# Two engines share the evictions of a graph attention in another way, and its loop bodies grow from two heads to four

## The edit

Of each group's eight chunks, ScalarE now scales those numbered 1, 2, 4, 5 and 7, in place in PSUM, and VectorE adds each of them into the group's sum by one operation that reads PSUM. VectorE scales chunk 0 by one operation with the inverse broadcast, and handles chunks 3 and 6 as it did odd chunks, in four operations. The buffers for scaled chunks in SBUF and their three additions go. VectorE's eviction of a chunk stands one step later than before. The loop bodies of all engines hold four heads (128 units, 8 bodies) where they held two.

```diff
-    BODY_UNITS = 2 * HEAD_UNITS
+    BODY_UNITS = H * HEAD_UNITS
+    BODIES = B
+    GROUPS = H * NQ
...
-    assert EVICT_LAG == 2 and O_RING == 4 and NCH % 2 == 0 and NCH // 2 == 4
+    BY_SCALAR = (1, 2, 4, 5, 7)
+    assert EVICT_LAG + 1 < O_RING and 0 not in BY_SCALAR
...
-        scaled = [sb(f"scaled{i}", [P, NCH // 2, QT, DH], F32) for i in range(2)]
...
-                hold(sp, summed, 2 + NQ * (H * b + h) + g + 1, sp_held)
+                hold(sp, evicted, O_RING + NCH * (NQ * (H * b + h) + g + 1), sp_held)
...
-                    pe.wait_ge(qk_loaded[hh], 8 * DMA * (it + 1))
+                    pe.wait_ge(qk_loaded[hh % 2], 8 * DMA * (H // 2 * it + hh // 2 + 1))
...
-                pe.wait_ge((even_evicted, odd_evicted)[u % 2], BODY_UNITS // 2 * it + u // 2 + 1)
+                pe.wait_ge(evicted, BODY_UNITS * it + u + 1)
...
-            with pe.Fori(0, PAIR_COUNT - 1) as it:
+            with pe.Fori(0, BODIES - 1) as it:
                 for u in range(BODY_UNITS):
                     products(it, u)
                     scores(it, u + AHEAD + 1)
...
-            def evict_even(it, u):
-                group, j = u // NCH, u % NCH
+            def scale(it, u):
                 act.wait_ge(inverse_ready, BODY_UNITS * it + u + 1)
-                if j == 0:
-                    act.wait_ge(summed, GROUPS * it + group + 1)
                 for t in range(QT):
-                    last = nc.scalar.activation(scaled[group % 2][:, j // 2, t, :], o_ps[u % O_RING][:, t, 0:DH],
-                                                ACT.Identity, scale=inverse[u % O_RING][:, t:t + 1])
-                last.then_inc(even_evicted, 1)
+                    place = o_ps[u % O_RING][:, t, 0:DH]
+                    last = nc.scalar.activation(place, place, ACT.Identity, scale=inverse[u % O_RING][:, t:t + 1])
+                last.then_inc(scaled, 1)
 
             def step(it, u, first):
                 exponentiate(it, u)
                 at = (it, u - ACT_LAG) if u >= ACT_LAG else (it - 1, u - ACT_LAG + BODY_UNITS)
-                if at[1] % 2 == 0 and (u >= ACT_LAG or not first):
-                    evict_even(*at)
-
-            act.sem_inc(even_evicted, 2)
+                if at[1] % NCH in BY_SCALAR and (u >= ACT_LAG or not first):
+                    scale(*at)
+
             for u in range(BODY_UNITS):
                 step(0, u, first=True)
-            with act.Fori(1, PAIR_COUNT) as it:
+            with act.Fori(1, BODIES) as it:
                 for u in range(BODY_UNITS):
                     step(it, u, first=False)
             for u in range(BODY_UNITS - ACT_LAG, BODY_UNITS):
-                if u % 2 == 0:
-                    evict_even(PAIR_COUNT - 1, u)
+                if u % NCH in BY_SCALAR:
+                    scale(BODIES - 1, u)
...
-            def evict_odd(it, u):
+            def scaled_count(it, u):
+
+                group, j = u // NCH, u % NCH
+                return len(BY_SCALAR) * (GROUPS * it + group) + sum(other <= j for other in BY_SCALAR)
+
+            def evict(it, u):
+                count = BODY_UNITS * it + u
                 group, j = u // NCH, u % NCH
                 i = group % 2
-                dve.wait_ge(inverse_ready, BODY_UNITS * it + u + 1)
-                if j > 1:
-                    dve.wait_ge(odd_evicted, BODY_UNITS // 2 * it + u // 2 + 2)
+                if j > 0:
+                    dve.wait_ge(evicted, O_RING + count)
                 elif not (isinstance(it, int) and it == 0 and group < 2):
-                    dve.wait_ge(context_stored[i], DMA * (NQ * it + group // 2))
+                    dve.wait_ge(context_stored[i], DMA * (GROUPS // 2 * it + group // 2))
+                parts = o_ps[u % O_RING][:, :, 0:DH]
+                if j in BY_SCALAR:
+                    dve.wait_ge(scaled, scaled_count(it, u))
+                    nc.vector.tensor_tensor(context[i][:], parts, context[i][:], ALU.add).then_inc(evicted, 1)
+                    return
+                dve.wait_ge(inverse_ready, count + 1)
+                if j == 0:
+                    nc.vector.tensor_tensor(context[i][:], parts,
+                                            inverse[u % O_RING][:].unsqueeze(2).to_broadcast([P, QT, DH]), ALU.mult
+                                            ).then_inc(evicted, 1)
+                    return
                 for t in range(QT):
-                    part, factor = o_ps[u % O_RING][:, t, 0:DH], inverse[u % O_RING][:, t:t + 1]
-                    if j == 1:
-                        last = nc.vector.tensor_scalar(context[i][:, t, :], part, factor, None, ALU.mult)
-                    else:
-                        last = nc.vector.scalar_tensor_tensor(out=context[i][:, t, :], in0=part, scalar=factor,
-                                                              in1=context[i][:, t, :], op0=ALU.mult, op1=ALU.add)
-                last.then_inc(odd_evicted, 1)
-
-            def add_even(it, group, stage):
-                i = group % 2
-                if stage == 0:
-                    dve.wait_ge(even_evicted, 2 + NCH // 2 * (GROUPS * it + group + 1))
-                    nc.vector.tensor_tensor(scaled[i][:, 0:2], scaled[i][:, 0:2], scaled[i][:, 2:4], ALU.add
-                                            ).then_inc(partly_summed, 1)
-                elif stage == 1:
-                    dve.wait_ge(partly_summed, 2 * (GROUPS * it + group) + 1)
-                    nc.vector.tensor_tensor(scaled[i][:, 0], scaled[i][:, 0], scaled[i][:, 1], ALU.add
-                                            ).then_inc(partly_summed, 1)
-                else:
-                    dve.wait_ge(partly_summed, 2 * (GROUPS * it + group) + 2)
-                    dve.wait_ge(odd_evicted, 2 + NCH // 2 * (GROUPS * it + group + 1))
-                    nc.vector.tensor_tensor(context[i][:], context[i][:], scaled[i][:, 0], ALU.add
-                                            ).then_inc(summed, 1)
-
-            def finish_unit(it, u, first):
-                group, j = u // NCH, u % NCH
-                if u % 2:
-                    evict_odd(it, u)
-                elif j > 0 and group > 0:
-                    add_even(it, group - 1, j // 2 - 1)
-                elif j > 0 and not first:
-                    add_even(it - 1, GROUPS - 1, j // 2 - 1)
+                    last = nc.vector.scalar_tensor_tensor(out=context[i][:, t, :], in0=parts[:, t],
+                                                          scalar=inverse[u % O_RING][:, t:t + 1],
+                                                          in1=context[i][:, t, :], op0=ALU.mult, op1=ALU.add)
+                last.then_inc(evicted, 1)
...
             def step(it, u, first, last):
-                at = (it, u - EVICT_LAG) if u >= EVICT_LAG else (it - 1, u - EVICT_LAG + BODY_UNITS)
-                behind = u >= EVICT_LAG or not first
-                if behind:
-                    invert(*at)
+                to_invert = behind(it, u, EVICT_LAG, first)
+                to_evict = behind(it, u, EVICT_LAG + 1, first)
+                if to_invert:
+                    invert(*to_invert)
                 if not (last and u + MASK_AHEAD >= BODY_UNITS):
                     mask(it, u + MASK_AHEAD)
-                if behind:
-                    finish_unit(*at, first=first)
-
-            dve.sem_inc(odd_evicted, 2)
-            dve.sem_inc(summed, 2)
+                if to_evict:
+                    evict(*to_evict)
+
+            dve.sem_inc(evicted, O_RING)
...
-            with dve.Fori(1, PAIR_COUNT - 1) as it:
+            with dve.Fori(1, BODIES - 1) as it:
                 for u in range(BODY_UNITS):
                     step(it, u, first=False, last=False)
             for u in range(BODY_UNITS):
-                step(PAIR_COUNT - 1, u, first=False, last=True)
+                step(BODIES - 1, u, first=False, last=True)
             for u in range(BODY_UNITS - EVICT_LAG, BODY_UNITS):
-                invert(PAIR_COUNT - 1, u)
-                finish_unit(PAIR_COUNT - 1, u, first=False)
-            for stage in range(3):
-                add_even(PAIR_COUNT - 1, GROUPS - 1, stage)
+                invert(BODIES - 1, u)
+            for u in range(BODY_UNITS - EVICT_LAG - 1, BODY_UNITS):
+                evict(BODIES - 1, u)
...
-            with pool.Fori(0, PAIR_COUNT) as it:
+            with pool.Fori(0, BODIES) as it:
                 for u in range(BODY_UNITS):
                     if BY_REST[u]:
                         pool.wait_ge(probs_ready, BODY_UNITS * it + u + 1)
```

More of the change, by code:

```diff
@@ L472, in attend_layer0 @@
     HEAD_UNITS = NQ * NCH
-    BODY_UNITS = 2 * HEAD_UNITS
-    PAIR_COUNT = B * PAIRS
-    UNITS = BODY_UNITS * PAIR_COUNT
-    GROUPS = 2 * NQ
+    BODY_UNITS = H * HEAD_UNITS
+    BODIES = B
+    GROUPS = H * NQ
     NT = N // P
@@ L482, in attend_layer0 @@
     ACT_LAG = MASK_AHEAD + EVICT_LAG
-    assert BODY_UNITS % P_RING == 0 and NCH % O_RING == 0 and AHEAD < P_RING and PAIR_COUNT > 2
```

(29 more changed lines are left out.)

## The program it belongs to

```python
kc = k.reshape(B, H, Nc, CHUNK, Dh)            # CHUNK = 256, Nc = 8
vc = v.reshape(B, H, Nc, CHUNK, Dh)
scores = jnp.einsum('bhnd,bhjcd->bhnjc', q, kc) / jnp.sqrt(jnp.asarray(Dh, dtype=q.dtype))
scores = jnp.clip(scores, -10.0, 10.0)
mask = adj_matrix.reshape(N, Nc, CHUNK)[None, None]
scores = jnp.where(mask == 0, jnp.asarray(-10.0, scores.dtype), scores)
attn = jax.nn.softmax(scores, axis=-1)
ctx = jnp.einsum('bhnjc,bhjcd->bhnd', attn, vc)
```

## Baseline

| | |
|---|---|
| time, median of 3 runs | 4172.07 us (4167.02 to 4176.34) |
| the profiled execution | 4176.68 us, span 4174.9 us |
| busy share of the span | TensorE 88%, VectorE 85%, ScalarE 73%, GpSimd 48% |
| 500 to 700 us: busy of 200 us | VectorE 193.5, TensorE 186.1, GpSimd 181.5, ScalarE 158.9 us |
| 700 to 2400 us: busy of 1700 us | VectorE 1575.8, TensorE 1521.5, GpSimd 1450.0, ScalarE 1279.9 us |

### Its profile

How to read it: one execution, slowest core, us unless ns; L and a number is a source line. 1 busy time by engine, 2 the same in 40 slices (tenths; PEclk the granted TensorE clock), 3 DMA queues, 4 the chain that set the end, 5 groups by cost and what they waited for, 6 DMA issues and landing times. The chain is left out here.

```text
span 4174.9 us, 161302 instructions
## 1 busy us (share of the span) xinstructions
PE 3671.8 (88%) x66772; PEld 2780.0 (67%) x66772; DVE 3561.0 (85%) x7034; ACT 3028.9 (73%) x4441; POOL 1989.5 (48%) x1128
## 2 busy tenths in 40 slices
PE   7988799888899888898888998995898988988986
PEld 4555456555555555565555666884898988988886
DVE  5666699999999999999999998783888988988986
ACT  3333478777777777777777785774988888888885
POOL 1111489888898888888888994331000000000000
PEclk9999999999999999999999998998998999999998
DMA  6777412212122122221221214654212122122122
GB/s 212 228 230 228 144 35 62 62 35 61 38 60 62 35 62 47 51 60 39 58 60 38 62 36 153 219 196 144 70 51 91 43 84 91 55 71 91 55 71 63
DMA packets 360116, 370.72 MB, mean 89 GB/s; under 512 B 157552, under 2 KB 324592, under 8 KB 353264
## 3 DMA queue, kind: packets, MB, share of 16 engines
q1 hardware_dynamic: 359408, 360.31, 29.1%
HBM read 222.89 MB, written 137.36 MB: 86 GB/s over the span
## 5 line engine op out<-in xcount | busy, mean ns | idle before, releaser
L763 POOL TENSOR_TENSOR attend_rest<-attend_probs 128x1024 f16<-128x1024 f32 x896 | 1762.5, 1996 | 295.8 <-ACT attend_probs L641 293.0
L641 ACT ACTIVATE attend_probs<-attend_probs,const_exp_bias 128x1024 f32<-128x1024 f32 x1024 | 1180.8, 1153 | 505.4 <-DVE attend_probs L678 505.3
L678 DVE SCALAR_TENSOR_TENSOR attend_probs<-attend_s_ps,layer_clip_mask 128x1024 f32<-128x1024 f32 x1024 | 1220.6, 1192 | 48.1 <-issue 27.0
L1457 PE MATMUL attend_acc<-attend_high,attend_positive 128*128 128x65 bf16 x8192 | 1080.9, 196 | 108.7 <-DVE attend_negative L1542 81.3
L1457 PE MATMUL attend_acc<-attend_low,attend_negative 128*128 128x65 f16 x8192 | 1080.6, 197 | 19.5 <-issue 19.5
L1457 PE MATMUL attend_acc<-attend_high,attend_negative 128*128 128x65 bf16 x8192 | 1080.9, 196 | 14.5 <-issue 14.3
L1457 PE MATMUL attend_acc<-attend_low,attend_positive 128*128 128x65 f16 x8192 | 1081.0, 196 | 4.8 <-issue 4.8
L1489 ACT ACTIVATE attend_sign<-attend_src_row,attend_factors 128x2048 int8<-128x2048 f32 x512 | 987.7, 1989 | 118.6 <-DVE attend_positive L1537 103.4
L619 PEld LDWEIGHTS attend_o_ps<-attend_values,attend_probs 128*128 128x128 bf16 x7168 | 662.7, 98 | 434.4 <-issue 377.0
L1457 PEld LDWEIGHTS attend_acc<-attend_high,attend_positive 128*128 128x128 fp8e4 x8192 | 823.0, 100 | 126.4 <-issue 123.7
L1457 PEld LDWEIGHTS attend_acc<-attend_low,attend_negative 128*128 128x128 fp8e4 x8192 | 815.2, 100 | 16.0 <-issue 15.7
(11 more groups left out here) (135 smaller groups left out, 6316.3 us busy)
## 6 DMA issues: line engine op xcount, KB each, us to landing
attend_src_row<-src_rows SPq DMA_DIRECT2D x32, 1024.0 KB, 5.3
v_ones<-finish_v SPq DMA_DIRECT2D x16, 1072.0 KB, 8.3
attend_value_rows<-v_ones SPq DMA_DIRECT2D x32, 536.0 KB, 3.5
v_split<-project_v_out SPq DMA_DIRECT2D x32, 520.0 KB, 3.0
v_whole<-project_v_sum SPq DMA_DIRECT2D x32, 520.0 KB, 4.8
attend_values<-v_split SPq DMA_DIRECT2D x32, 520.0 KB, 7.0
attend_whole<-v_whole SPq DMA_DIRECT2D x32, 520.0 KB, 8.0
project_x_in<-in_x SPq DMA_DIRECT2D x32, 512.0 KB, 5.9
```

What stands on the lines that cost most here:

```text
L641: nc.scalar.activation(probs[u % P_RING][:], probs[u % P_RING][:], ACT.Exp, bias=c.exp_bias[:], scale=SCALE).then_inc(probs_ready, 1)
L678: nc.vector.scalar_tensor_tensor(out=probs[u % P_RING][:], in0=s_ps[u % S_RING][:], scalar=-RAW_CLIP, in1=c.clip_mask[:, KT * j:KT * (j + ...
L763: nc.gpsimd.tensor_tensor(rest[u % P_RING][:], p[:], p[:].bitcast(BF16)[:, :, 1::2], ALU.subtract).then_inc(rest_ready, 1)
L1457: mm = nc.tensor.matmul(to[:, side * DV:(side + 1) * DV], matrices[side][:, j2, cols], part[:, side, j, :], start=first, stop=False, skip_ ...
```

## A guess before measuring

VectorE was taken to set the pace. 25 us kept from its freed work after waits for ScalarE, and some 65 us from eight fewer loop turns, made minus 90 us: 4082 us, range 4000 to 4160 us.

## Timing with the edit

New time over old: 0.986, so faster.

The kernel after takes 4117.03 us (median of 4 runs, 4105.19 to 4127.84) against 4172.42 us before: ratio 0.986, with an interval of 0.9842 to 0.9878. It is 55 us, or 1.4%, faster: clear of the noise, but a small change. The execution that was profiled is the slowest of the four, 4127.84 us with a span of 4126.1 us.

The account below looks back on a forecast made before the run.

Parts of the forecast that it names:

- What bounds the kernel: Where the change acts, VectorE sets the pace; between 700 and 2400 us it waits little, nearly all at loop turns.
- The price of a turn: Loop turns: 109 us of VectorE waits at 13 turns, about 8.4 us each; eight turns fewer give some 65 us.
- The sum: VectorE's work per group, after waits for ScalarE (25 us kept), plus fewer loop turns (some 65 us): minus 90 us.
- The work freed on VectorE: Per group of eight chunks, 3.7 us goes and 2.5 us comes: 1.2 us freed, 154 us in all without waits.
- What ScalarE gives back: Additions waiting for scaling behind the exponential: five waits of 0.2 to 0.3 us return 1.0 to 1.5 us a group.
- the small gain left over: VectorE's freed work less its waits for ScalarE's scaling: 0.2 us a group kept, 25 us in all.
- the two terms: VectorE's work in each of 128 groups, 25 us gained after waits, and the loop turns, some 65 us gained.
- The way to the other side: Slower scaling within PSUM lengthens five waits by 0.2 us; 128 groups lose 130 us, about 4210 us; slower had 0.11.

## Looking back

### Why the prediction was right in direction and too large in size

**The main cause of the gain is the halving of the loop turns.** Forecast were 4082 us, 90 us less; measured are 4117.0 us, 55 us less. With the four-head bodies alone and the old evictions the kernel takes 4095.2 us against 4187.3 us, a ratio of 0.9782 (0.9764 to 0.98), which is more than the whole change brought (0.986, 0.9842 to 0.9878). Beside four-head bodies the other evictions lose: 0.8% by the two ratios (0.986 over 0.9782, two chips), and 25 us by the attention's length from its first to its last mask (1970.4 against 1945.6 us). If only 2% or more is called faster, the outcome is "the same", to which the prediction gave a chance of 0.07 against 0.82 for faster.

**What bounds the kernel: right.** VectorE was said to set the pace, with its few waits at loop turns. In the kernel before, a quiet group (eight chunks that no loop turn falls into) takes 14.73 us with one wait of 0.16 us on VectorE; its waits for its own issue number 13, as often as its loop turns back, and TensorE's number 14, as often as TensorE's loop does.

**The price of a turn: the waits were right, a part of the work was left out.** It was put at 8.4 us, VectorE's waits from 700 to 2400 us shared out over 13 turns, and eight turns at 65 us. With the longer bodies alone the attention from its first to its last mask is 90 us shorter at an unchanged quiet group, 11.3 us a turn. VectorE's waits account for 8.5 us of this, as forecast. Another 2.2 us is VectorE's three additions in SBUF, which took 17.7 us less in all: behind each turn of the kernel before each of them is long once, 4.8 us for the three in place of 2.0 us, because they wait for a subtraction of GpSimd that runs beside them (shown under the last heading). The sum took them at one price in every group. About 0.6 us a turn stays open.

At the first turn, where TensorE and GpSimd turn back but VectorE and ScalarE have their first body written out and run on, the two groups around it took 7.3 us more than two quiet ones in the kernel before; at the other 13 turns it was 11.4 us on average. The waits at a turn are in part those of a slower TensorE: its granted clock fell to 1.2 GHz at every turn after it had fallen idle, for 3.4 to 10.2 us, and its matmuls that fell into these stretches took 35.6 us longer over all 14 turns than at 2.4 GHz, an estimate from the lengths of a unit's matmuls at either level. The prediction did not name the clock; as far as it held VectorE up it is contained in the waits that were counted. The Trainium skill ("Runtime: NRT & Kernel Launch", Instruction fetch mechanics) says that a taken branch to code outside the fetched window stalls the engine until that code has come. The trace agrees as far as it goes: about 2.9 us of waiting for issue at each turn of TensorE. The page gives no time for it.

**The work freed on VectorE: right in total, by luck.** 1.2 us a group was forecast, and VectorE's busy time fell by 155 us, 1.21 us for each of 128 groups. But in a quiet group it fell by 0.87 us only, from 14.57 to 13.70 us; some 39 us of the 155 us come from the long additions behind the turns, which the forecast did not know of. An addition of 128x256 out of PSUM was estimated at 0.42 us and took 0.42 us. The row that it was read from, the third addition in SBUF, stands behind a turn where GpSimd happened to be idle; its median is 0.53 us.

**What ScalarE gives back: seen rightly, but the small gain left over was a loss.** The prediction saw the wait, an addition that follows a scaling that stands behind the exponential of the chunk just masked, and put it at 1.0 to 1.5 us a group, so that 0.2 us was kept. In a quiet group of the kernel after the waits grew by 1.18 us, from 0.16 to 1.34 us, within that range. What was too large is the 1.2 us that they were set against, since the rest of the group shrank by 0.87 us only. A part of the difference is that VectorE's operations overlap in the records where nothing is waited for: behind a mask the next one starts about 0.08 us before the mask's end, while one that had to wait starts behind it. Three more waits in a group so take some 0.24 us by themselves, an estimate that no run tests. So the group grew from 14.73 to 15.04 us. Over the whole attention that is 40 us lost where 25 us gained were forecast. That the order on ScalarE is the cause of the waits is shown: with the scaling put ahead of the exponential, and nothing else changed, the waits for it fell from 148 to 6 us, the group to 14.10 us, and the time to 3991.1 us, 0.9538 of the kernel before.

**The sum: the two terms do not add.** The other evictions alone, with two-head bodies, take 4159.7 us, 28 us below the kernel before, about what was forecast for them, but for another reason. Their quiet groups lose 40 us as well, and gain 62 us at the turns: 39 us because the additions in SBUF that were long behind a turn are gone, the rest by shorter waits there. With four-head bodies there are fewer turns to gain at: 15 us (62 us over the quiet groups with the longer bodies alone, 47 us in the kernel after). Added up, the parts alone give 28 and 92 us, 120 us; together they give 55 us. From first to last mask the ledger is 40 us lost in the groups and 105 us gained at the turns. Against the forecast the groups came out 65 us worse and the turns 40 us better, so that the total came as near as it did is in part luck.

**The way to the other side did not come.** Scaling within PSUM is not slower than scaling into SBUF: one operation took 287 ns on average where it had taken 307 ns. The waits were already long enough without it.

Open is how the waits of a turn divide among the engines' own turns and TensorE's clock, and whether VectorE's own turn is cheaper or only hidden behind the wait for TensorE where the new evictions are used; no run separates that.

### What to carry to other kernels

Work taken off the pacing engine counts only once the engine that hands it its operands is ready sooner too: follow one unit through both queues, and put the short operation that somebody waits for ahead of the long one that nobody needs yet (here that order alone was worth 3.3%, more than twice the whole change). Count the waits for issue against the number of loop turns; where they match, a longer body is a change of its own, to be priced from the length of a quiet group against the whole stretch, not from the waits of one engine: an operation that waits for another engine inside itself shows as busy. Two gains that both come from the same loop turns do not add.

### What the runs showed that was not expected

GpSimd's subtraction became faster, though no line of it changed. It has 896 operations in every kernel; in the kernel before and with the longer bodies alone one takes 1996 and 1999 ns, in the kernel after 1893 ns. The kernel after:

```profile
L748 POOL TENSOR_TENSOR attend_rest<-attend_probs 128x1024 f16<-128x1024 f32 x896 | 1675.4, 1893 | 317.2 <-ACT attend_probs L638 296.6
```

The longer bodies alone:

```profile
L763 POOL TENSOR_TENSOR attend_rest<-attend_probs 128x1024 f16<-128x1024 f32 x896 | 1763.0, 1999 | 205.3 <-ACT attend_probs L641 204.1
```

What went with it is VectorE's addition of two operands in SBUF, which took 848 ns with the longer bodies alone for 128x256 elements, while the addition of as many with one operand in PSUM takes 423 ns (longer bodies alone, then kernel after):

```profile
L712 DVE TENSOR_TENSOR attend_scaled<-attend_scaled 128x256 f32<-128x256 f32 x128 | 108.5, 848 | 0.0
```

```profile
L696 DVE TENSOR_TENSOR attend_context<-attend_o_ps,attend_context 128x256 f32<-128x256 f32 x640 | 270.4, 423 | 155.0 <-ACT attend_o_ps L645 148.1
```

Both engines slowed each other down while those additions ran. In the kernel before a subtraction that ran beside one of the three additions took 2022 ns on average, one that did not 1892 ns. And each of the 127 additions of line L712 that ran beside a subtraction ended 0.28 us after it, whatever its own length: those of the quiet groups started 1.38 us into a subtraction and took 0.79 us, those behind a loop turn 0.63 us into one and took 1.55 us. Where GpSimd was idle, an addition of this size took 0.42 us (15 of line L717). The wider one took 0.68 us the one time that GpSimd was idle. So a part of what looked like VectorE's work was waiting for GpSimd: some 0.5 of 2.0 us in a quiet group and 3.3 of 4.8 us behind a turn. The Trainium skill ("SBUF — State Buffer", SBUF: two separate sides) says that a VectorE operation with two SBUF inputs and a GpSimd operation that reads SBUF hold one shared port exclusively, each for its whole length; these lengths agree with that. GpSimd was not the limit here, so the 87 us of its busy time bought nothing by itself.
